# Attention on transposed scores: scores made a second time with the keys on partitions, in place of transposes of P

**Profile.** The page is one execution under the profiler, slowest core; times in us unless marked ns, Lnnn a source line. Parts: engine busy times, 40 slices in busy tenths (PEclk is TensorE's granted clock), DMA queues, the critical chain, the costliest instruction groups (busy, mean ns, idle before and its releaser), DMA issues.

```text
span 2810.0 us, 41969 instructions
## 1 busy us (share of the span) xinstructions
PE 2772.4 (99%) x14906; PEld 2206.4 (79%) x14906; DVE 1625.6 (58%) x2489; ACT 1371.0 (49%) x2594; POOL 485.1 (17%) x602
## 2 busy tenths in 40 slices
PE   8999999999999999999999999999999999999998
PEld 6777777777776888888888888888877777777775
DVE  5866866866867443434343434344666666666666
ACT  5866866866867343534343443434333333333331
POOL 2111211211211030302021211212120220220200
PEclk9999999999999999999999999999999999999999
DMA  5333323323334310101010101031210010010001
GB/s 176 92 81 101 84 76 99 99 77 84 97 85 150 112 53 0 53 0 52 0 52 0 52 0 52 8 133 46 68 38 16 30 46 16 31 46 16 31 31 45
DMA packets 52350, 163.40 MB, mean 58 GB/s; under 512 B 8672, under 2 KB 8672, under 8 KB 42592
## 3 DMA queue, kind: packets, MB, share of 16 engines
q1 hardware_dynamic: 52192, 161.26, 18.7%
HBM read 85.73 MB, written 25.17 MB: 39 GB/s over the span
## 4 chain that ended last, share of the span: by engine, by line
PE 95%; ACT 2%; DVE 1%; issue 1%; DMA 0%; SPq 0%; ACTq 0%; DVEq 0%
PE bank L745 50%; PE bank L771 12%; PE bank L456 7%; PE bank L378 5%; PE bank L487 4%; PE bank L910 4%; PE bank L433 4%; PE bank L393 3%; PE bank L537 3%; ACT P L449 1%; PE bank L277 1%; PE bank L497 1%; PE bank L1232 1%; PE bank L227 0%; DMA bo<-outb 0%
## 5 line engine op out<-in xcount | busy, mean ns | idle before, releaser
L745 PE MATMUL bank<-h,up 128*128 128x512 f32 x6144 | 1431.4, 391 | 0.7 <-issue 0.7
L745 PEld LDWEIGHTS bank<-h,up 128*128 128x128 f32 x6144 | 1149.9, 188 | 241.0 <-issue 1.4
L449 ACT ACTIVATE P<-bank,negmax 128x512 f32<-128x512 f32 x512 | 352.7, 691 | 108.4 <-DVE negmax L438 102.4
L762 ACT ACTIVATE act<-bank 128x512 f32<-128x512 f32 x256 | 153.2, 598 | 491.0 <-PE bank L745 343.0
L438 DVE TENSOR_REDUCE negmax<-bank 128x1 f32<-128x512 f32 x512 | 341.1, 682 | 83.4 <-PE bank L433 83.4
L771 PE MATMUL bank<-hidden,dn 128*128 128x512 f32 x1536 | 367.6, 389 | 0.0
L801 DVE TENSOR_TENSOR prod<-bank,act 128x512 f32<-128x512 f32 x128 | 88.5, 692 | 472.2 <-PE bank L745 472.2
L771 PEld LDWEIGHTS bank<-hidden,dn 128*128 128x128 f32 x1536 | 288.3, 188 | 59.8
L456 PE MATMUL bank<-ident,P 128*128 128x128 f32 x2048 | 309.7, 274 | 10.8 <-ACT ss L316 5.7
L456 PEld LDWEIGHTS bank<-ident,P 128*128 128x128 f32 x2048 | 249.7, 141 | 80.9 <-issue 13.9
L975 ACT ACTIVATE act<-hid 128x512 f32<-128x512 f32 x128 | 81.0, 632 | 362.8 <-DVE hid L997 362.8
(11 more groups left out here) (116 smaller groups left out, 2718.4 us busy)
## 6 DMA issues: line engine op xcount, KB each, us to landing
QK<-stage SPq DMA_DIRECT2D x384, 128.0 KB, 2.4
xr<-x SPq DMA_DIRECT2D x24, 1024.0 KB, 4.8
xn<-x SPq DMA_DIRECT2D x23, 1024.0 KB, 4.9
x<-xr SPq DMA_DIRECT2D x16, 1024.0 KB, 3.9
rawB<-wB SPq DMA_DIRECT2D x16, 768.0 KB, 6.0
rawC<-wC SPq DMA_DIRECT2D x16, 512.0 KB, 3.6
out<-xr SPq DMA_DIRECT2D x7, 1024.0 KB, 3.9
rawD<-wD SPq DMA_DIRECT2D x8, 512.0 KB, 5.8
```

Of the source, the lines that this page charges most:

```text
L449: act_.activation(P[:, n % 4], bank[S_BANK[n % 3]][:, :], ACT.Exp, bias=negmax[:, n:n + 1], accum_out=sums[:, n // UN % 2, c:c + 1]).then_ ...
L745: mm = pe.matmul(bank[to][:, :], up[:, p, a, D * half + 128 * kt:D * half + 128 * kt + 128], h[:, par, c, kt], start=(k == 0), stop=(k == 11))
L762: act_.activation(act[:, p], bank[G_BANK][:, :], func).then_inc(s_act, 1)
```

**Old kernel.**

- median of 3 runs: 2812.47 us (2810.56 to 2812.7)
- profiled execution: time, span: 2811.8 us, 2810.0 us
- mean granted TensorE clock: 0.998
- busy, whole span: PE 2772.4, DVE 1625.6, ACT 1371.0, POOL 485.1 us
- busy in 405 to 520 us, within the attention stage: PE 114.03, DVE 81.60, ACT 84.32, POOL 20.55 of 115 us
- share of the chain that ended last: transposes of P (L456) 7%, scores (L433) 4%, values (L487) 4%
- copies of the stack (L417): 384, 128 KB each, median 2.4 us from issue to landing

**Reference program.**

```python
def attention(x, W_q, W_k, W_v, W_o):              # x: (8, 512, 512), 16 heads of 32
    q, k, v = split(x @ W_q.T), split(x @ W_k.T), split(x @ W_v.T)
    attn = softmax(sqrt(16 / 512) * einsum('bnqd,bnkd->bnqk', q, k), axis=-1)
    return merge(einsum('bnqk,bnkd->bnqd', attn, v)) @ W_o.T
h = gamma * rmsnorm(x) + beta                       # gamma, beta, alpha from the condition
x = x + alpha * attention(h)
x = x + f_alpha * swiglu(ada_rmsnorm(x))            # hidden 2048
x = x + quantised_down(val * gelu(gate))            # hidden 2048, 8-bit activations, ternary weights
```

**Patch.** The unit of work becomes an octet: four heads and 256 queries, eight octets a tile. Scores are still made with queries on partitions, but only for the maxima. The maxima of an octet (128x8) are transposed, split into a high and a low part and put by four small copies into two added rows of Q, where K has rows of ones. A second pair of 256-column matmuls of 98 rows then gives the shifted scores with keys on partitions, and ScalarE's exponential writes them as the values' operand. The transposes of P, the evacuations and the sums of the exponential go. GpSimd adds the four blocks of keys, a matmul with ones sums over the partitions, and VectorE takes the reciprocal of 128x512. The normalisation of the next tile is spread over the engines' programs anew: GpSimd keeps its squares and multiplications, VectorE takes the low parts. Stacks wait until the last shifted scores of their pair of octets are made, and the rows of ones are set once. The loops over tiles of TensorE, GpSimd and SyncE are written out. The programs before the first tile make the first scores. Removed lines of the functions shown above are left out of the diff.

```diff
 UN = 16
-NU = GR * UN
-NP = NU // 8
-PTS = 6
-LAG = 3
-VLAG = LAG + 8
-N_SLOT = LAG + 2
-ROWS_SLOT = LAG + 8
-MOD_SLOTS = (15, 17, 19, 21)
-HI_SLOTS = (26, 28, 30, 32)
+OCT = 2 * GR
+ROWS = 4 * 16
...
+MODS_AT = ((1, 5), (2, 1), (3, 0), (3, 7))
+HI_AT = ((3, 3), (3, 4), (3, 5), (4, 0))
+LO_AT = ((3, 5), (3, 6), (4, 0), (4, 1))
+PROJECT = (2, 2, 2, 2, 2, 1, 0, 1, 2, 2, 2, 2, 2, 2, 0, 0)
+def score_of(k, r):
+    return (k + 1, 4 + r) if r < 4 else (k + 2, r - 4)
+def shared_order(last):
+    order = [("norm_sum", 0, 0)]
+    for k in range(OCT):
+        for r in range(8):
+            order.append(("score",) + score_of(k, r))
+            if r == 4:
+                order.append(("row", k + 1, 0))
+            if r == 6 and k == 0:
+                order.append(("norm_rows", 0, 0))
+    return [e for e in order if e[1] < OCT or not last]
+SHARED = [shared_order(False), shared_order(True)]
...
-        QK = place("QK", [96, 2, 2, 4, L], R, W + 48 * KB)
+        QK = place("QK", [98, 2, 2, 4, L], R, W + 48 * KB)
-        PT = [place(f"PT{i}", [128, 4, 256], F, (H + 16 * KB + 4 * KB * i) if i < 4 else
+        PT = [place(f"PT{i}", [128, 4, 4, 256], F, at) for i, at in enumerate((H + 16 * KB, X + 44 * KB))]
-        P = place("P", [128, 4, L], F, X + 16 * KB)
+        acc = place("acc", [128, 4, 256], F, X + 16 * KB)
+        mrow = place("mrow", [8, 2, 128], R, X + 22 * KB)
...
+        def shared_at(b, entry):
+            return SHARED[b == B - 1].index(entry)
+        def shared_bank(b, entry):
+            return bank[S_BANK[shared_at(b, entry) % 2]]
+        def take_shared(pe, b, entry):
+            i, tile = shared_at(b, entry) - 2, b
+            if i < 0:
+                tile, i = b - 1, i + len(SHARED[0])
+            kind, n, j = SHARED[tile == B - 1][i]
+            if kind == "score":
+                at_least(pe, s_nm, 8 * (OCT * tile + n) + j + 1)
+            elif kind == "row":
+                at_least(pe, s_ml, OCT * tile + n + 1)
+            elif kind == "norm_sum":
+                pe.wait_ge(s_rc, 4 * (tile + 1) + 1)
+            else:
+                pe.wait_ge(s_nr, tile + 2)
+            return shared_bank(b, entry)
+        def scores(pe, b, n, j):
+            o = OCT * b + n
+            to = take_shared(pe, b, ("score", n, j))
+            i, u = place_of(o)
+            if o % 2 == 0 and j == 0:
+                pe.wait_ge(s_stk[i], STACK * (o // 4 + 1))
+            hh, qt = j // 2, j % 2
+            pe.matmul(to[:, :], QK[0:96, i, 0, hh, 256 * u + 128 * qt:256 * u + 128 * qt + 128],
+                      QK[0:96, i, 1, hh], start=True, stop=True).then_inc(s_S, 1)
+        def neg_max(dve, b, n, j):
+            o = OCT * b + n
+            dve.wait_ge(s_S, 8 * o + j + 1)
+            c = 8 * (o % OCT) + 4 * (j % 2) + j // 2
+            dve.reduce_max(negmax[:, c:c + 1], shared_bank(b, ("score", n, j))[:, :], AX.X,
                            negate=True).then_inc(s_nm, 1)
...
+        def rows(pe, b, n):
+            o = OCT * b + n
+            to = take_shared(pe, b, ("row", n, 0))
+            pe.wait_ge(s_nm, 8 * o + 8)
+            c = 8 * (o % OCT)
+            pe.transpose(to[0:8, 0:128], negmax[:, c:c + 8], ident[:, :]).then_inc(s_mt, 1)
+        def rows_hi(act_, b, n):
+            o = OCT * b + n
+            act_.wait_ge(s_mt, o + 1)
+            at_least(act_, s_mr, ROWS * o)
+            act_.activation(mrow[:, 0], shared_bank(b, ("row", n, 0))[0:8, 0:128], ACT.Copy).then_inc(s_mh, 1)
+        def rows_lo(dve, b, n):
+            o = OCT * b + n
+            dve.wait_ge(s_mh, o + 1)
+            dve.tensor_tensor(mrow[:, 1], shared_bank(b, ("row", n, 0))[0:8, 0:128], mrow[:, 0],
+                              ALU.subtract).then_inc(s_ml, 1)
+        def rows_place(sp, b, n):
+            o, (i, u) = OCT * b + n, place_of(n)
+            sp.wait_ge(s_ml, o + 1)
+            for a in range(2):
+                for qt in range(2):
+                    c = 256 * u + 128 * qt
+                    sp.dma_start(QK[96 + a:97 + a, i, 0, :, c:c + 128].bitcast(F),
+                                 mrow[4 * qt:4 * qt + 4, a].bitcast(F)).then_inc(s_mr, 16)
+        def shifted(pe, b, k, r):
+            o, (i, u) = OCT * b + k, place_of(k)
+            if r == 0:
+                pe.wait_ge(s_mr, ROWS * (o + 1))
+            at_least(pe, s_exp, 8 * o + r - 1)
+            half, hh = r // 4, r % 4
+            for t in range(2):
+                mm = pe.matmul(bank[E_BANK[r % 2]][:, 256 * t:256 * t + 256],
+                               QK[:, i, 1, hh, 256 * half + 128 * t:256 * half + 128 * t + 128],
+                               QK[:, i, 0, hh, 256 * u:256 * u + 256],
+                               start=True, stop=True)
+            mm.then_inc(s_E, 1)
+        def probs(act_, b, k, r):
+            o = OCT * b + k
+            act_.wait_ge(s_E, 8 * o + r + 1)
+            if r == 0:
+                at_least(act_, s_PV, o - 1)
+                at_least(act_, s_acc, 3 * (o - 1))
+            half, hh = r // 4, r % 4
+            act_.activation(PT[k % 2][:, 2 * half:2 * half + 2, hh],
+                            bank[E_BANK[r % 2]][:, :].rearrange("p (t q) -> p t q", t=2), ACT.Exp).then_inc(s_exp, 1)
+        def add_keys(pool, b, k):
+            o = OCT * b + k
+            src = [PT[k % 2][:, kt].rearrange("p h q -> p (h q)") for kt in range(4)]
+            to = acc[:, :, :].rearrange("p h q -> p (h q)")
+            pool.wait_ge(s_exp, 8 * o + 4)
+            at_least(pool, s_sum, o)
+            pool.tensor_tensor(to, src[0], src[1], ALU.add).then_inc(s_acc, 1)
+            if k == 0:
+                norm_mul(pool, b + 1, 0)
+            pool.wait_ge(s_exp, 8 * o + 8)
+            pool.wait_ge(s_acc, 3 * o + 1)
+            pool.tensor_tensor(to, to, src[2], ALU.add).then_inc(s_acc, 1)
+            pool.wait_ge(s_acc, 3 * o + 2)
+            pool.tensor_tensor(to, to, src[3], ALU.add).then_inc(s_acc, 1)
+        def values(pe, b, k):
+            o, g = OCT * b + k, k // 2
+            pe.wait_ge(s_exp, 8 * o + 8)
+            if k == 0:
+                for i in range(2):
+                    pe.wait_ge(s_pjf[i], jobs_before(b, i))
+            if k % 2 == 0:
+                at_least(pe, s_of, GR * b + g)
             for kt in range(4):
...
                 for hh in range(4):
                     c = (4 * g + hh) * DH
                     mm = pe.matmul(bank[PV_BANK][32 * hh:32 * hh + 32, 256 * (k % 2):256 * (k % 2) + 256],
...
+                                   V[:, kt, c:c + DH], PT[k % 2][:, kt, hh], start=(kt == 0), stop=(kt == 3))
+            mm.then_inc(s_PV, 1)
+        def key_sums(pe, b, k):
+            o = OCT * b + k
+            pe.wait_ge(s_acc, 3 * o + 3)
+            if k % 2 == 0:
+                at_least(pe, s_of, GR * b + k // 2)
+            for hh in range(4):
+                mm = pe.matmul(bank[SUM_BANK][32 * hh:32 * hh + 32, 256 * (k % 2):256 * (k % 2) + 256],
+                               ones[:, 0:DH], acc[:, hh], start=True, stop=True)
+            mm.then_inc(s_sum, 1)
+        def group_norm(dve, b, g):
+            n = GR * b + g
+            dve.wait_ge(s_sum, OCT * b + 2 * g + 2)
+            at_least(dve, s_oh, n)
+            at_least(dve, s_ol, n)
+            dve.reciprocal(Of[:, :], bank[SUM_BANK][:, :]).then_inc(s_rec, 1)
+            dve.wait_ge(s_PV, OCT * b + 2 * g + 2)
+            dve.wait_ge(s_rec, n + 1)
+            dve.tensor_tensor(Of[:, :], bank[PV_BANK][:, :], Of[:, :], ALU.mult).then_inc(s_of, 1)
...
         def pe_A(pe, b, last):
             jobs = JOBS_LAST if last else JOBS_TILE
...
+            take_shared(pe, b, ("norm_sum", 0, 0))
+            norm_sum(pe, b + 1, S_BANK[0])
+            for k in range(OCT):
+                for r in range(8):
+                    shifted(pe, b, k, r)
+                    n, j = score_of(k, r)
+                    if n < OCT or not last:
+                        scores(pe, b, n, j)
+                    if r == 6 and k > 0:
+                        key_sums(pe, b, k - 1)
+                        values(pe, b, k - 1)
+                    if k < 4 or not last:
+                        i = 8 * (k % 2) + r
+                        project_pair(pe, jobs, b, k // 2, sum(PROJECT[:i]), sum(PROJECT[:i + 1]))
+                    if r == 4 and (k + 1 < OCT or not last):
+                        rows(pe, b, k + 1)
+                    if r == 6 and k == 0:
+                        at = S_BANK[shared_at(b, ("norm_rows", 0, 0)) % 2]
+                        take_shared(pe, b, ("norm_rows", 0, 0))
+                        norm_rows(pe, b + 1, at)
             if not last:
...
+                project_v(pe, jobs, b, 0)
+                values(pe, b, OCT - 1)
+                project_v(pe, jobs, b, 1)
+                project_v(pe, jobs, b, 2)
+                key_sums(pe, b, OCT - 1)
+                project_v(pe, jobs, b, 3)
+                for m in range(KT):
```

(219 more changed lines are left out.)

128 lines of the change are left out of this document (24 added, 104 removed).

**After the run.** Run time went up by 9.7%.

The kernel after takes 3084.9 us against 2812.4 us, a ratio of 1.097 with an interval of 1.095 to 1.099: 272.5 us slower. Behind the attention stage nothing changed: the first matmul of the gated layer starts 276 us later, and so does the last. A tile of attention can be read from the moments at which SyncE stores the result of one tile after another.

The account below looks back on a forecast made before the run. TensorE was taken as the limit, busy 114.0 of 115 us; its work falls to 102 us a tile, waits add 28, less overlap 126, so 80 us more over 8 tiles: 2890 us, range 2790 to 2980.

Parts of the forecast that it names:

- the reciprocal's hold on the scores: Attention tile: the reciprocal holds VectorE and through it TensorE's scores, costing 2 us net a tile.
- the length of a tile before: Attention stage before the change: a tile takes about 115 us, with TensorE busy 114.0 of them.
- 4 us set off for overlap: Sum of a tile's terms: 102 + 28 = 130 us, lowered for some overlap to 126.
- the rows of the maxima: Their chain of transpose, ScalarE, VectorE and four copies takes 5.5 to 6 us against 4.4 of work, seven times: 9 us.
- TensorE's own work falls to some 102 us a tile: Attention tile: transposes removed (31 and 2 us), matmuls (17) and key sums (3.5) added, 12 us less a tile.
- The stack makes TensorE wait 5 us three times a tile, 15 us: Twelve Q and K copies, issued over 9.2 us and landing 2.4 later, outlast about 5.5 us of TensorE work.
- The prediction's other case: Copies issue at 0.6 us or less, rows and stack hide, 12 us a tile come through: 2725 us; faster 0.15.
- The reciprocal takes about 3.4 us: VectorE's reciprocal of 512 elements, scaled from 0.24 us for 16 elements against 0.16 for a 4-element operation.
- the store and load at a tile's start: Behind the store and load of a tile, the maxima's rows cost TensorE another 2 us of waiting.
- GpSimd's sums stay just hidden: GpSimd's three sums of 1024, at 1.3 us per 512, fill 7.8 of an octet's 9 us and stay hidden.
- 11 us a tile, and 8 tiles give 80 us: Attention stage: 126 us a tile against 115, about 11 us more, and 80 us over 8 tiles.

**Why the kernel became slower, and where the prediction failed.**

The main cause is two waits that the new order puts on TensorE's path, and the low clock that follows them. One is for the stack, the twelve copies that put Q and K into 96 rows; the other is for VectorE, held by a reciprocal of 128x512. With the stack's copies left out of the tiles the kernel took 2929 us, with the reciprocal replaced by a copy 2975, with both 2844, against 3085 for the change and 2812 before: the two together carry 241 of the 273 us. With both waits kept and filled by useless matmuls it took 3020 us, and the granted clock of a tile was 0.99 instead of 0.88: at least 65 us of the loss is matmuls run at 1.2 GHz behind idle time. A tile of 140 us is 101.5 us of work at full clock (the busy time of a tile at a clock of 1.00, with both causes gone), 14.9 us of waits for the stack, 9.2 behind the reciprocal and 3.3 of smaller waits; the 11 left over are the clock.

The prediction was 2890 us, 2790 to 2980, from 11 us more a tile; 31 us more were measured. The direction was right, the size was not: +273 against +78. Three steps made it too low: the clock, which it left out (11 us a tile), the reciprocal's hold on the scores (2 us against 9.2) and the length of a tile before (115 us against 108.8); with 4 us set off for overlap they outweigh the rows of the maxima, which were put too high (11 us against 1.5). Point by point:

- *TensorE's own work falls to some 102 us a tile.* It did, to 101.5 us, but by luck, since both numbers that it was worked out from were wrong and cancelled. The starting point was 7 us too high (107.7 us busy in a tile, not 114 to 115), and the saving was put at 12 to 12.5 us and is 6.2. A step with two projections got shorter by 0.19 us (1.14 to 0.95), where 0.22 were forecast, and only 44 of the 64 steps have two; a step without projections took 0.59 us before (449.10 to 449.69) and 0.58 after (510.21 to 510.79). The eight transposes of the maxima were in no term of TensorE's work: a step of two projections takes 1.25 us with one and 0.95 us without, so they cost some 2.5 us a tile, an estimate.
- *A tile takes 115 us.* Wrong, and the first step that failed. 115 us was the width of the stretches in which busy time was read, not the length of a tile. The stores of before stand 108.8 us apart. The base was 6 us too high, about 50 us over eight tiles.
- *The stack makes TensorE wait 5 us three times a tile, 15 us.* The mechanism and the number are right: 5.46, 4.01 and 5.46, together 14.9 us. The parts are not: 9.2 us of issue and 2.4 of landing were set against 5.5 us of work, which makes 6.1 and was put at about 5. Measured were 9.6 us to the end of the stack and 4.15 us of work, both about 2 us less, so the size is in part luck. The prediction's other case, copies issued at 0.6 us or less that hide the stack, came close in its condition (0.65 us) and not in what follows: the stack stayed exposed.
- *The reciprocal takes about 3.4 us.* Right: 3.35 us. *It costs 2 us net a tile.* Wrong: 9.2. It runs three times between the scores of a tile, and VectorE owes a multiplication and two maxima behind it, so TensorE, with two banks of scores, waits about 3.1 us each time. With the reciprocal replaced by a copy those waits were 0.41 to 0.44 us. The Trainium skill, page "VectorE: DVE Perf Modes", section "First, the fixed hardware budget", describes the reciprocal as an iterative divide with a repeat count of 8. No run shows the repeat; what the trace shows is 6.5 ns an element (3348 ns for 512) against 1.35 for the multiplication (692 ns).
- *The rows of the maxima cost 9 us, and the store and load at a tile's start 2.* Wrong: 1.5 us, once, for the first octet (four heads and 256 queries), which has no value matmuls between the transpose and the use. There it took 4.7 us from the transpose to the use (495.02 to 499.70), where 5.5 to 6 had been forecast. In the next octet TensorE has 4.7 us of other work in between (506.07 to 510.79), the values' 1.9 us and the key sums among it, so the rows are hidden, if barely.
- *GpSimd's sums stay just hidden.* Right: 2.38 to 2.41 us each, and TensorE waits for them in the last tile only (1.15 and 1.53 us).
- *The granted clock.* Not in the sum, and the largest single term missing from it. It was 1.00 in the tiles before, and the forecast added some 25 us of idle time a tile without asking what it would do to the clock. Behind each wait for the stack the granted clock is 0.50 for 3.5 to 5.5 us of work, and some 11 us a tile are lost. The Trainium skill, page "TensorE: Matmul & The Clock Gate", section "Part 1: The HAM clock gate (the "warmup" mystery)", says that the clock depends on how busy the engine has been of late; the trace agrees, and the filled waits are the test of it.
- *11 us a tile, and 8 tiles give 80 us.* Eight times 11 is 88. The tiles are not alike either: the part ahead of the first store grew by 49 us, and 11.9 of them are waits for two more stacks, 5.65 and 6.24 us, which the prediction did not count; the last tile, with fewer projections to fill its steps, waits for GpSimd and VectorE as well and is 30 us longer.

With the stack, the rows, the work and the reciprocal as predicted but the base read rightly, the forecast would have been 126 less 109, 17 us a tile and about 2950 us. Add 4 us set off for overlap that did not come, 7 for the reciprocal, 11 for the clock and 2 for small waits, and take off 10 for the rows and the start: 31 us a tile, where 140.0 less 108.8 were measured.

Three things stay open. The later tiles take 143.4 us instead of 140.0, with a clock of 0.86 instead of 0.88; their waits for the stack are 1.5 us longer (16.4 us), the rest has no cause shown. With both causes gone a tile only equals that of before, 108.7 us, because 5 to 6 us of small waits are left and the clock is still below 1.00 in most tiles; whether that can be removed was not tried. And no run started the stack earlier, or split the reciprocal, which would have shown what the change is worth when its result stays right.

**What to carry to other kernels.**

Replacing work on the limiting engine by a longer chain of engines only pays if each new chain is shorter than the work that stands between its start and its use; here 6 us of TensorE work a tile were bought with 27.5 us of waits. Price idle time of TensorE at more than its length: here 27.5 us of it cost another 11 us through the clock. Read the period of a loop from something that happens once in each pass, such as a store, and never from the width of a window.

**What the runs showed of the hardware.**

- The granted clock was 0.50 behind all three waits of 4.0 to 5.5 us of the tile shown, but also behind one of 1.5 us, and behind two of the three of 3.1 us and not behind the first. The same length of wait can cost or not. Filling the waits with 93 useless matmuls brought back 9 us a tile.
- SyncE issued one copy per 0.6 us for 2 KB, and per 0.65 us for 64 KB and 128 KB alike. Copies of 384 KB were issued every 0.95 us and took 5.2 us to land (those of 128 KB 2.3 us); a stack of 1.5 MB within SBUF took 8.3 us with four copies and 9.6 us with twelve.
- The reciprocal of 128x512 from PSUM took 3348 ns, 4.8 times a multiplication of that shape (692 ns).
- Two matmuls with 98 rows and 256 columns take as long as one of 512 columns: the next matmul follows 0.25 us after their start (491.23 to 491.48), and 0.23 us after that of a score matmul (490.53 to 490.76). A step of two of them, a score matmul and two projections repeats every 0.95 us (490.53 to 491.48); before, with four transposes of 128 columns in place of the two, it took 1.14 us.
